# Loading the later batches of x by indirect DMAs from GpSimd instead of plain DMAs from the SP queue

## The chip, the core and the metric

The kernel runs on one core of one Trainium2 chip. The metric is the device time of one execution in microseconds (us). Before the change it is 558.41 us, the median of three runs (557.39 to 559.28).

The engines are named as the profile names them: PE is TensorE, DVE is VectorE, ACT is ScalarE, POOL is GpSimd and SP is SyncE. Each engine works through its own list of instructions in order. They meet only through semaphores: `then_inc` raises one, `wait_ge` holds the engine until it has reached a value.

## The reference

The program is one layer: cross attention with a decay mask and no softmax, then a mixture of experts. Cut to what matters:

```
x:   (4, 512, 256) float32          ctx: (4, 512, 256) float32
q = xpos(layernorm(x) @ Wq)         k = xpos_inverse(ctx @ Wk)        v = ctx @ Wv
x = x + ((q @ k^T) * decay_mask) @ v
n = layernorm(x)
w, chosen = top 8 of softmax(n @ router_w + router_b) over 64 experts
x = x + sum over experts of w_e * (silu(n @ w1_e + b1_e) @ w2_e + b2_e)
      + two shared MLPs of 512 hidden units
```

## The kernel before

The kernel has two stages. The attention stage runs once for each of the four batches (b = 0 to 3, 512 rows each, held as LT = 4 tiles of 128 rows). The expert stage then runs over two halves of 1024 rows; each half passes 40 chunks of 128 hidden units. Every large product is done three times with operands split in a high and a low part (`three`, lines 187 to 189). All of x stays in one SBUF tile, `x_sb`, of 128 partitions x 16 tiles x 256 numbers, and results are added into it.

The order of the work is written out by hand in the list of each engine. For the start of the kernel these matter:

- SP issues all loads (lines 213 to 245): x of batch 0 in two parts, the weights of K and Q, the context of batch 0, the identity matrix, x of batch 1 (`load_x(1)`), the weights of V, the two rotation tables, context 1, small things, and later x of batch 2, context 2, x of batch 3 and context 3. Before context 2 SP waits for `s_cTlo0` and before context 3 for `s_cTlo`. The expert weights follow behind that.
- DVE takes the statistics of batch 0 (`stats_of`, line 708), the low parts of the weights, the split of context 0 (lines 843 and 845), the statistics of batch 1 (it waits for `s_x[1]`, line 846), then rotates K and Q of batch 0, combines q (`combine_q0`, lines 819 and 820), and does three small things (`rw`, `sb2s`, `b2_hilo`, lines 856 to 860) ahead of `decayed(0, 0)` (line 752). The statistics of batches 2 and 3 come after `decayed` of batches 0 and 1.
- POOL's list at the start is: two memsets (lines 964 and 965), `scale_shift(0)` (1/sqrt of the variance by a power, line 973, and the shift, line 975), the low part of V's weights (`w_lo[2]`, line 1007), `scale_shift(1)`, `combine_k(0)` (lines 993 and 994), `ctx_lo(1)` (line 998), and then the loop over batches with `scale_shift(2)` as its first step. Later POOL also issues plain DMAs (`cw_store`, line 1003, and stores of the output, line 1029).
- ACT normalises (line 563) a batch after its `scale_shift`.
- PE warms up on zeros (line 392), transposes the normalised batch 0 (line 294), projects K and Q of batch 0, then V (it waits for `s_wvlo`, which `w_lo[2]` raises), and transposes batch 1. Then comes the loop: `scores(0, 0)` waits for `s_q0` and for `s_k` of `combine_k(0)` (lines 407 to 411), `scores(0, 1)` follows, and `project_q(1)` waits for `s_sc`, which `decayed(0, 0)` raises (line 309).

Of the kernel before, what the change touches and what calls it, by code (L numbers as in the profile page):

```python
# [24 lines left out]
P = 128  # L25
# [5 lines left out]
def build(nc, x, ctxT, wqkv, router_w, router_b, w_ffn, b1T, b2, sb2T, ident, table_q, table_k, decay, out):  # L31
    _, BT, D = x.shape
# [6 lines left out]
    LT = L // P  # L39
# [11 lines left out]
    with ExitStack() as st:  # L51
        def sb(name, shape, dt=F32):
            return st.enter_context(nc.sbuf_tensor(name, shape, dt))

        def sem(name):
            return st.enter_context(nc.semaphore(name))
# [7 lines left out]
        x_sb = sb("x_sb", [P, BT, D])  # L64
# [30 lines left out]
        mv = sb("mv", [P, 2, LT, 2])  # L95
        veps = sb("veps", [P, 2, LT])
        zeros = sc[:, 0:D]
        neg_mean = sb("neg_mean", [P, 2, LT])
        minus_half = sb("minus_half", [P, LT])
        rstd = sb("rstd", [P, 2, LT])  # L100
# [41 lines left out]

        s_whi, s_wlo, s_wvlo, s_rwhi, s_rwlo = sem("s_whi"), sem("s_wlo"), sem("s_wvlo"), sem("s_rwhi"), sem("s_rwlo")
        s_mh, s_sb2s, s_zeros = sem("s_mh"), sem("s_sb2s"), sem("s_zeros")
        s_b2hi, s_b2hilo = sem("s_b2hi"), sem("s_b2hilo")


# [62 lines left out]

        @block.sync
        def _(sp):
            def load_x(b):
                sp.dma_start(x_sb[:, b * LT:(b + 1) * LT, :], x[:, b * LT:(b + 1) * LT, :]).then_inc(s_x[b], 16)

            def load_w(i):
                sp.dma_start(w_raw[:, i], wqkv[:, i]).then_inc(s_w[i], 16)

            for i in range(2):
                rows = slice(i * LT // 2, (i + 1) * LT // 2)  # L220
                sp.dma_start(x_sb[:, rows, :], x[:, rows, :]).then_inc(s_x0[i], 16)
            load_w(1)
            load_w(0)
            sp.dma_start(cT[:, 0], ctxT[0]).then_inc(s_ctx[0], 16)
            sp.dma_start(id_sb[:], ident).then_inc(s_ident, 16)
            load_x(1)
            load_w(2)
            sp.dma_start(tabk_sb[:], table_k).then_inc(s_tabk, 16)
            sp.dma_start(tabq_sb[:], table_q).then_inc(s_tabq, 16)
            sp.dma_start(cT[:, 1], ctxT[1]).then_inc(s_ctx[1], 16)  # L230
            sp.dma_start(decay_sb[:], decay).then_inc(s_decay, 16)
            sp.dma_start(rw_raw[:], router_w).then_inc(s_rw, 16)
            sp.dma_start(rb_sb[:], router_b.partition_broadcast(P)).then_inc(s_rb, 16)
            for i in range(NBLK):
                sp.dma_start(b1_sb[:, i], b1T).then_inc(s_small, 16)
            sp.dma_start(sb2_sb[:], sb2T).then_inc(s_small, 16)
            for i in range(2):
                sp.dma_start(b2_raw[i * E:(i + 1) * E, :], b2).then_inc(s_small, 16)
            for b in range(2, B):
                load_x(b)  # L240
                if b == 2:
                    sp.wait_ge(s_cTlo0, 1)
                else:
                    sp.wait_ge(s_cTlo, b - 2)
                sp.dma_start(cT[:, b % 2], ctxT[b]).then_inc(s_ctx[b], 16)

            def load_w1(c, slot):
                sp.dma_start(w1_raw[:, slot], w_ffn[bass.ds(c, 1), :, 0:KT * P]
                             .rearrange("o p (k h) -> p (o k) h", k=KT)).then_inc(s_w1in[slot], 16)

            def step(half, i, first, shared):
                for slot in range(2):
                    c = i * 2 + slot
                    g = c + half * CHUNKS

                    ahead = (c + 1) % CHUNKS if isinstance(c, int) else c + 1
                    if not (half and isinstance(c, int) and c == CHUNKS - 1):
                        if not (half == 0 and first and slot == 0):
                            sp.wait_ge(s_w1lo, g)
                        load_w1(ahead, 1 - slot)  # L260
                    if not (first and half == 0):
                        sp.wait_ge(s_w2lo, g - 1)
                    sp.dma_start(w2_raw[:, slot], w_ffn[bass.ds(c, 1), :, KT * P:]
                                 .rearrange("o p n -> p (o n)")).then_inc(s_w2in[slot], 16)
                    if shared:
                        continue
                    if first and slot == 0:
                        for b in range(half * NBLK, (half + 1) * NBLK):
                            sp.wait_ge(s_cwout[b], 16)
                        if half == 0:  # L270
                            sp.wait_ge(s_k, B)
                    if not (first and half == 0):
                        sp.wait_ge(s_hcw, NBLK * (c + half * ROUTED - 1))
                    for e in range(2):
                        sp.dma_start(cwb[e * H:(e + 1) * H, slot, :],
                                     cw_dram[bass.ds(c * 2 + e, 1), half * HALF:(half + 1) * HALF]
                                     .broadcast_to([H, HALF])).then_inc(s_cwb[slot], 16)
            load_w1(0, 0)
            for half in range(2):
                over_chunks(sp, half, step)  # L280
            for i in range(NBLK * BANKS, 2 * NBLK * BANKS):
                sp.wait_ge(s_y, i + 1)
                rows = slice(i * TILES, (i + 1) * TILES)
                sp.dma_start(out[:, rows], x_sb[:, rows]).then_inc(s_store[1], 16)
            sp.wait_ge(s_store[1], 16 * NBLK * BANKS)
# [414 lines left out]
        def _(dve):  # L700
# [142 lines left out]
            dve.tensor_copy(cT_hi[:], cT[:, 0]).then_inc(s_cThi0, 1)  # L843
            dve.wait_ge(s_cThi0, 1)
            dve.tensor_tensor(cT_lo[:], cT[:, 0], f32(cT_hi[:]), ALU.subtract).then_inc(s_cTlo0, 1)
            dve.wait_ge(s_x[1], 16)
            stats_of(1, *rows_1)
            x_lo(0, ps[2])
            dve.wait_ge(s_tabk, 16)
# [13 lines left out]
            for b in range(B):  # L863
                decayed(b, 0)
                decayed(b, 1)
                if b + 2 < B:
                    dve.wait_ge(s_x[b + 2], 16)
                    stats_of(b + 2, *rows_1)
                if 2 <= b < B - 1:
                    route_2(b - 2)  # L870
                if b + 1 < B:
                    rotate_q(b + 1)
                if b >= 1:
                    x2_lo(b - 1)
                if b == B - 1:
                    cw_rest(b - 2, ps[1][:, 1, :])
                if b + 1 < B:
                    rotate_k(b + 1)
                if b == 1:
                    w1_rest(0, 1)  # L880
                    w1_rest(1, 2)
                    w2_rest(0, 1)
                attended(b)
                if b == B - 1:
                    attended_stats(b)
                if 2 <= b < B - 1:
                    cw_rest(b - 2, ps[2][:, 1, :])
                if b >= 1:
                    route_0(b - 1)
                if b < B - 1:  # L890
                    if b >= 1:
                        route_1(b - 1)
                    if b + 2 < B:
                        x_lo(b + 2, ps[1])
                    attended_stats(b)
                if b == B - 2:
                    route_2(b - 1)
# [65 lines left out]
        def _(pool):  # L963
            pool.memset(zeros[:], 0.0).then_inc(s_zeros, 1)
            pool.memset(minus_half[:], -0.5).then_inc(s_mh, 1)
            pool.wait_ge(s_mh, 1)

            def scale_shift(b, which, s_ve, s_used, s_rs, s_shift):

                pool.wait_ge(s_ve, b + 1)  # L970
                if b >= 1:
                    pool.wait_ge(s_used, LT * b)
                pool.tensor_tensor(rstd[:, which, :], veps[:, which, :], minus_half[:], ALU.pow).then_inc(s_rs, 1)
                pool.wait_ge(s_rs, b + 1)
                pool.tensor_tensor(shift[:, which, :], neg_mean[:, which, :], rstd[:, which, :],  # L975
                                   ALU.mult).then_inc(s_shift, 1)
# [11 lines left out]
            def combine_k(b):  # L988

                pool.wait_ge(s_rotk, b + 1)  # L990
                if b >= 1:
                    pool.wait_ge(s_ps, 2 * b)
                pool.tensor_tensor(k_[:, 0, :], rot_k[0][:, 0, :], rot_k[1][:, 1, :], ALU.subtract)
                pool.tensor_tensor(k_[:, 1, :], rot_k[0][:, 1, :], rot_k[1][:, 0, :], ALU.add).then_inc(s_k, 1)
# [8 lines left out]
                pool.dma_start(cw_dram[:, b * L:(b + 1) * L], cwT[:, b % 2]).then_inc(s_cwout[b], 16)  # L1003

            scale_shift(0, *rows_1)
            pool.wait_ge(s_whi, 3)
            pool.tensor_tensor(w_lo[:, 2], w_raw[:, 2], f32(w_hi[:, 2]), ALU.subtract).then_inc(s_wvlo, 1)
            scale_shift(1, *rows_1)
            combine_k(0)
            ctx_lo(1)  # L1010
            for b in range(B):
# [97 lines left out]
```

## Time and profile before

| | |
|---|---|
| median of 3 runs | 558.41 us |
| profiled execution, first to last instruction (span) | 555.1 us |
| PE busy | 546.1 us (98%) |
| DVE, ACT, POOL busy | 340.7, 297.4, 40.4 us |
| POOL instructions that count as busy | 46 |
| mean DMA traffic | 115 GB/s |

The page gives no time of its own for the profiled execution beside its span. The span is 3.3 us under the median of the runs, which is what lies around the first and the last instruction.

A busy PE is not a PE at its peak, since ends of matmuls are modelled. The chain of waits is followed back from the last instruction, and shows which work set the end. Instructions that issue a DMA from SP stand in the timeline as SPq; their length is the time to issue and not the transfer.

### The profile page before, as it was taken

The page shows a single profiled execution, that of the slowest core. Times are in us where ns is not written, and L with a number is a line of the kernel's source. Part 1 is how long each engine was busy: PE and PEld are TensorE (multiplying, and loading weights), DVE is VectorE, ACT ScalarE, POOL GpSimd, SP SyncE. Part 2 cuts the span into 40 slices and gives each one's busy share as a digit, 9 for nine tenths or more (in the row PEclk, how much of TensorE's full clock was granted, in tenths as well). Part 3 has the DMA queues.
Part 4 walks back from the last instruction along what each step waited for, and adds up shares of the span by engine and source line. Part 5 has one row for each costly group of instructions (what it writes and reads, how often), then busy time and mean ns, then how long its engine had stood idle before and what let it go on. Part 6 is the DMA issues. An engine that isn't in the chain of part 4 may idle for free.

```text
span 555.1 us, 8929 instructions
## 1 busy us (share of the span) xinstructions
PE 546.1 (98%) x2468; PEld 443.2 (80%) x2468; DVE 340.7 (61%) x685; ACT 297.4 (54%) x549; POOL 40.4 (7%) x46
## 2 busy tenths in 40 slices
PE   8899999999999999999999999999999999999996
PEld 6687888788888888888888878888888888888885
DVE  6877887765656565656573375565656565654343
ACT  4425324465656565656585655565656565656552
POOL 2445342000000000000000000000000000000000
PEclk9999999999999999999999999999999999999999
DMA  8500004445554555554311075555465545441102
GB/s 306 180 21 1 1 11 103 126 123 144 140 149 135 148 136 151 133 153 131 88 46 57 21 217 162 152 131 156 127 155 128 162 121 161 124 131 47 48 11 76
DMA packets 37535, 63.99 MB, mean 115 GB/s; under 512 B 5648, under 2 KB 26512, under 8 KB 37520
## 3 DMA queue, kind: packets, MB, share of 16 engines
q1 hardware_dynamic: 37040, 62.22, 41.1%
q0 software_dynamic: 480, 1.57, 0.9%
q8 instruction: 8, 0.13, 0.1%
q14 instruction: 7, 0.06, 0.0%
HBM read 61.16 MB, written 2.62 MB: 115 GB/s over the span
## 4 chain that ended last, share of the span: by engine, by line
PE 95%; DVE 2%; DMA 1%; issue 1%; ACT 1%; POOL 0%; DVEq 0%; SPq 0%; ACTq 0%; POOLq 0%
PE ps L187 29%; PE ps L189 29%; PE ps L188 29%; PE ps L347 3%; PE ps L336 2%; PE ps L375 1%; DMA x_sb<-in_x 1%; PE ps L363 1%; PE ps L466 1%; PE ps L465 1%; PE ps L377 0%; ACT xn L563 0%; DVE x_sb L905 0%; PE ps L385 0%; PE ps L478 0%
## 5 line engine op out<-in xcount | busy, mean ns | idle before, releaser
L657 ACT ACTIVATE h<-ps,b_sb 128x512 f32<-128x512 f32 x160 | 110.0, 689 | 143.8 <-PE ps L189 143.7
L921 DVE TENSOR_TENSOR h<-h,cwb 128x512 f32<-128x512 f32 x128 | 88.4, 692 | 123.9 <-ACT h L657 123.9
L187 PE MATMUL ps<-xn_lo,w_hi 128*128 128x512 f32 x320 | 126.4, 395 | 0.0
L189 PE MATMUL ps<-xn_hi,w_hi 128*128 128x512 f32 x320 | 126.4, 395 | 0.0
L188 PE MATMUL ps<-xn_hi,w_lo 128*128 128x512 f32 x320 | 126.0, 394 | 0.0
L187 PE MATMUL ps<-h_lo,w_hi 128*128 128x512 f32 x320 | 125.3, 392 | 0.0
L188 PE MATMUL ps<-h_hi,w_lo 128*128 128x512 f32 x320 | 124.9, 390 | 0.0
L189 PE MATMUL ps<-h_hi,w_hi 128*128 128x512 f32 x320 | 124.9, 390 | 0.0
L933 DVE TENSOR_TENSOR h_lo<-h,h_hi 128x512 fp32r<-128x512 f32 x160 | 103.0, 684 | 8.5 <-ACT h_hi L671 7.4
L671 ACT CAST h_hi<-h 128x512 fp32r<-128x512 f32 x160 | 94.5, 622 | 1.9 <-DVE h L921 1.9
L187 PEld LDWEIGHTS ps<-h_lo,w_hi 128*128 128x128 f32 x320 | 60.1, 188 | 14.3 <-issue 0.7
L189 PEld LDWEIGHTS ps<-xn_hi,w_hi 128*128 128x128 f32 x320 | 60.0, 188 | 14.3
L188 PEld LDWEIGHTS ps<-xn_hi,w_lo 128*128 128x128 f32 x320 | 60.1, 188 | 14.2
L187 PEld LDWEIGHTS ps<-xn_lo,w_hi 128*128 128x128 f32 x320 | 60.1, 188 | 13.6 <-issue 0.2
L188 PEld LDWEIGHTS ps<-h_hi,w_lo 128*128 128x128 f32 x320 | 60.1, 188 | 12.9
L189 PEld LDWEIGHTS ps<-h_hi,w_hi 128*128 128x128 f32 x320 | 60.1, 188 | 12.9
L598 ACT CAST w_hi<-w_raw 128x256 fp32r<-128x256 f32 x80 | 32.6, 407 | 48.5 <-PE ps L189 48.5
L833 DVE TENSOR_TENSOR w_lo<-w_raw,w_hi 128x256 fp32r<-128x256 f32 x80 | 34.5, 433 | 36.3 <-ACT w_hi L594 36.3
L837 DVE TENSOR_TENSOR w_lo<-w_raw,w_hi 128x256 fp32r<-128x256 f32 x80 | 35.1, 438 | 13.7 <-ACT w_hi L598 8.3
L594 ACT CAST w_hi<-w_raw 128x256 fp32r<-128x256 f32 x80 | 31.6, 396 | 0.0
L563 ACT ACTIVATE xn<-x_sb,shift,rstd 128x256 f32<-128x256 f32 x28 | 14.5, 590 | 13.8 <-POOL shift L975 13.7
L1003 POOL DMA_DIRECT2D cw_by_expert<-cwT x4 | 2.4, 612 | 225.0 <-ACT cwT L586 225.0
(104 smaller groups left out, 409.6 us busy)
## 6 DMA issues: line engine op xcount, KB each, us to landing
cwb<-cw_by_expert SPq DMA_DIRECT2D x128, 256.0 KB, 3.9
w_raw<-in_w_ffn SPq DMA_DIRECT2D x160, 128.0 KB, 3.3
cT<-in_ctxT SPq DMA_DIRECT2D x4, 512.0 KB, 6.9
x_sb<-in_x SPq DMA_DIRECT2D x3, 512.0 KB, 7.7
out_rows<-x_sb POOLq DMA_DIRECT2D x2, 512.0 KB, 4.3
out_rows<-x_sb SPq DMA_DIRECT2D x4, 256.0 KB, 2.2
w_raw<-in_wqkv SPq DMA_DIRECT2D x3, 256.0 KB, 4.1
x_sb<-in_x SPq DMA_DIRECT2D x2, 256.0 KB, 3.3
```

Source lines behind the costliest of these rows:

```text
L187: pe.matmul(dst, l_hi, r_lo, start=first, stop=False)
L188: pe.matmul(dst, l_lo, r_hi, start=False, stop=False)
L189: return pe.matmul(dst, l_hi, r_hi, start=False, stop=last)
L347: last = pe.matmul(ps[3][:, t // 2, (t % 2) * D:(t % 2 + 1) * D], sc[:, at:at + P], v[:, m, :], start=m == 0, stop=m == t)
L594: act.copy(w1_hi[:, slot], w1_raw[:, slot]).then_inc(s_w1hi, 1)
L598: act.copy(w2_hi[:, slot], w2_raw[:, slot]).then_inc(s_w2hi, 1)
L657: act.activation(h[:, slot, n], ps[slot][:, n, :], ACT.Silu, bias=b1_sb[:, n, bass.ds(c, 1)]).then_inc(s_silu, 1)
L671: act.copy(h_hi[:, slot, n], h[:, slot, n]).then_inc(s_hhi, 1)
L833: dve.tensor_tensor(w1_lo[:, slot], w1_raw[:, slot], f32(w1_hi[:, slot]), ALU.subtract).then_inc(s_w1lo, 1)
L837: dve.tensor_tensor(w2_lo[:, slot], w2_raw[:, slot], f32(w2_hi[:, slot]), ALU.subtract).then_inc(s_w2lo, 1)
L921: dve.tensor_tensor(h[:, slot, n], h[:, slot, n], cwb[:, slot, n * BLK:(n + 1) * BLK], ALU.mult).then_inc(s_hcw, 1)
L933: dve.tensor_tensor(h_lo[:, slot, n], h[:, slot, n], f32(h_hi[:, slot, n]), ALU.subtract).then_inc(s_hlo, 1)
```

## The change

A list of row numbers is made on POOL (`iota`: partition p, column t holds 16 p + t), and x of batches 1, 2 and 3 is fetched by POOL with indirect DMAs, one for each tile of 128 rows. Each moves 128 rows of 1 KB (128 KB), where a plain load moved 128 rows of 4 KB (512 KB) at once. The SP queue no longer issues its three loads of 512 KB. The first four indirect DMAs stand ahead of `scale_shift(0)`, the next four between it and `w_lo[2]`, the last four between `scale_shift(1)` and `combine_k(0)`. DVE waits for four increments of 16 where it waited for one.

```diff
+        x_row = sb("x_row", [P, BT], mybir.dt.uint32)
...
-            def load_x(b):
-                sp.dma_start(x_sb[:, b * LT:(b + 1) * LT, :], x[:, b * LT:(b + 1) * LT, :]).then_inc(s_x[b], 16)
...
-            load_x(1)
             load_w(2)
...
             for b in range(2, B):
-                load_x(b)
                 if b == 2:
...
-            dve.wait_ge(s_x[1], 16)
+            dve.wait_ge(s_x[1], 16 * LT)
...
-                    dve.wait_ge(s_x[b + 2], 16)
+                    dve.wait_ge(s_x[b + 2], 16 * LT)
...
             pool.wait_ge(s_mh, 1)
 
+            pool.iota(x_row[:], [[1, BT]], base=0, channel_multiplier=BT).then_inc(s_xrow, 1)
+            pool.wait_ge(s_xrow, 1)
+
+            def gather_x(b):
+                for t in range(b * LT, (b + 1) * LT):
+                    pool.indirect_dma_start(x_sb[:, t, :], None, x.rearrange("p t d -> (p t) d"),
+                                            bass.IndirectOffsetOnAxis(x_row[:, t:t + 1], 0)).then_inc(s_x[b], 16)
+
+            gather_x(1)
...
             scale_shift(0, *rows_1)
+            gather_x(2)
             pool.wait_ge(s_whi, 3)
             pool.tensor_tensor(w_lo[:, 2], w_raw[:, 2], f32(w_hi[:, 2]), ALU.subtract).then_inc(s_wvlo, 1)
             scale_shift(1, *rows_1)
+            gather_x(3)
             combine_k(0)
             ctx_lo(1)
```

## Rows read from the trace of the kernel before

**Rows 1.** The page: busy time, and shares of the chain that ended last.

```profile
PE 546.1 (98%) x2468; PEld 443.2 (80%) x2468; DVE 340.7 (61%) x685; ACT 297.4 (54%) x549; POOL 40.4 (7%) x46
PE 95%; DVE 2%; DMA 1%; issue 1%; ACT 1%; POOL 0%; DVEq 0%; SPq 0%; ACTq 0%; POOLq 0%
```

**Rows 2.** Chain of waits, 0 to 46 us: start, us, what.

```profile
6.49 1.34 POOL rstd L973
...
22.50 1.11 DVE rw L856
...
25.31 1.16 DVE sc L752 x2
...
41.07 4.31 PE ps L336 x16
45.42 0.47 PE ps L187
```

**Rows 3.** Timeline of POOL: start, us, engine, line, operation, out<-in, count [idle before].

```profile
1.00 0.10 POOL L965 MEMSET minus_half<- 128x4 f32 x1
6.49 1.33 POOL L973 TENSOR_TENSOR rstd<-veps,minus_half 128x4 f32<-128x4 f32 x1 [5.40 <-DVE veps L714]
7.91 0.19 POOL L975 TENSOR_TENSOR shift<-neg_mean,rstd 128x4 f32<-128x4 f32 x1
12.35 1.28 POOL L1007 TENSOR_TENSOR w_lo<-w_raw,w_hi 128x512 fp32r<-128x512 f32 x1 [4.25 <-ACT w_hi L544]
13.59 1.01 POOL L973 TENSOR_TENSOR rstd<-veps,minus_half 128x4 f32<-128x4 f32 x1
14.68 0.20 POOL L975 TENSOR_TENSOR shift<-neg_mean,rstd 128x4 f32<-128x4 f32 x1
16.02 1.30 POOL L993 TENSOR_TENSOR h<-cwb 128x512 f32<-128x512 f32 x1 [1.13 <-DVE cwb L730]
17.28 1.30 POOL L994 TENSOR_TENSOR h<-cwb 128x512 f32<-128x512 f32 x1
22.26 2.35 POOL L998 TENSOR_TENSOR cT_lo<-cT,cT_hi 128x1024 fp32r<-128x1024 f32 x1 [3.69 <-ACT cT_hi L549]
```

**Rows 4.** Timeline of POOL after 310 us: its plain DMAs.

```profile
318.07 1.12 POOL L1003 DMA_DIRECT2D cw_by_expert<-cwT  x2 [220.94 <-ACT cwT L586]
327.50 0.57 POOL L1029 DMA_DIRECT2D out_rows<-x_sb  x1 [8.30 <-DVE x_sb L905]
```

**Rows 5.** Timeline of PE, DVE and ACT, 8 to 27 us.

```profile
8.17 0.69 DVE L843 CAST cT_hi<-cT 128x1024 fp32r<-128x1024 f32 x1 [0.60 <-DMA cT<-in_ctxT]
10.04 1.40 DVE L708 BATCH_NORM_STATS2 stats<-x_sb 128x6 f32<-128x256 f32 x4
10.46 0.48 PE L187 MATMUL ps<-cT_lo,w_hi 128*128 128x512 f32 x1
16.24 0.28 PE L187 MATMUL ps<-w_lo,cT_hi 128*128 128x256 f32 x1
14.92 2.08 ACT L563 ACTIVATE xn<-x_sb,shift,rstd 128x256 f32<-128x256 f32 x4 [2.64 <-POOL shift L975]
19.12 1.03 PE L294 MATMUL ps<-id_sb,xn 128*128 128x128 f32 x8
20.25 4.58 PE L336 MATMUL ps<-h 128*128 128x512 f32 x16
22.42 2.34 DVE L856 TENSOR_TENSOR rw<-rw_raw,rw 128x128 fp32r<-128x128 f32 x1
26.61 0.47 PE L187 MATMUL ps<-xT_lo,w_hi 128*128 128x512 f32 x1 [1.78 <-DVE sc L752]
```

**Rows 6.** Timeline of DVE: first `decayed` of batch 1 and statistics of batches 2 and 3.

```profile
26.92 1.39 DVE L708 BATCH_NORM_STATS2 stats<-x_sb 128x6 f32<-128x256 f32 x4
44.12 1.16 DVE L752 TENSOR_TENSOR sc<-ps,decay_sb 128x512 f32<-128x512 f32 x2 [2.32 <-PE ps L336]
```

**Rows 7.** Busy time by windows: window, length, five engines, PEclk, DMA share, GB/s.

```profile
3.00:6.00 3.00, 3.00 (x9) 2.43 (x8) 1.82 (x8) 0.42 (x1) 0.00 (x0) 1.00 0.96 312
24.80:26.60 1.80, 0.03 (x1) 0.02 (x1) 1.74 (x5) 0.00 (x0) 0.00 (x0) 1.00 0.52 162
```

More of the change, by code:

```diff
@@ L144, in build @@
         s_mh, s_sb2s, s_zeros = sem("s_mh"), sem("s_sb2s"), sem("s_zeros")
+        s_xrow = sem("s_xrow")
         s_b2hi, s_b2hilo = sem("s_b2hi"), sem("s_b2hilo")
```

## The prediction

> **What bounds the kernel now.** I read the page first. PE is busy for 98% of the span and has 95% of the chain that ended last; POOL is busy for 7% [rows 1]. So a microsecond that PE loses at the start is not won back: behind it lie some 500 us of matmuls in line. A microsecond that POOL loses costs nothing until somebody on PE's path waits for it. The whole question is therefore local: which POOL instructions of the first 25 us have a reader on the chain, and how late can each be.
>
> I read the chain of waits next, from 0 to 46 us, and then the timelines of POOL, PE and DVE over the same stretch. In the chain POOL stands once, with `rstd` of batch 0 at 6.49 [rows 2]. POOL sat idle for 5.40 us before it, waiting for DVE's variance [rows 3]. Later `combine_k(0)` is done at 17.28 + 1.30 = 18.6, while the scores that read it start at 20.25, held by q from DVE [rows 3, 5]. Behind the scores the chain does not run through PE either: `project_q(1)` starts at 26.61, after a wait for `decayed(0, 0)`, which DVE began at 25.31 because its small operation `rw` took 2.34 us beside POOL's `cT_lo` [rows 2, 3, 5]. From 24.8 to 26.6 PE was all but idle [rows 7].
>
> **What goes from the SP queue.** Three issues of about half a microsecond. Everything behind them is issued that much earlier, but nobody on the chain waits for those transfers: batch 1's statistics began at 10.04 directly behind other DVE work, and the statistics of batch 2 at 26.92 without a wait [rows 5, 6]. The one transfer behind which the early chain nearly stands is context 0 (DVE began at 8.17 after waiting for it [rows 5]), and it is ahead of `load_x(1)` in the queue. I cost the removal at nothing. What hides it is DVE's and PE's own work.
>
> **What comes to POOL, and its price.** The trace of before shows no indirect DMA and no iota. A plain DMA costs POOL 0.56 us (two in 1.12), and 0.57 for one over 128 partitions [rows 4]. That is the low end for c, the time of one indirect DMA on POOL, if the list is free. To read the list is at least an operation on a tiny tile, 0.20 like `shift`, which makes 0.76. To make 128 addresses one by one in software is work like the power in `rstd`, whose 1.01 is the dearest price of a tiny tile; with all of it c = 0.56 + 0.20 + 1.01, about 1.8 [rows 3]. I take half of that last term: c = 0.56 + 0.20 + 0.5, rounded to 1.3, nearer to the middle than to either end because each address is computed but no power is taken. The iota writes 16 columns: between the memset's 0.10 and the 0.31 by which the first `rstd` (1.33) exceeded the next (1.01), plus hand-overs [rows 3]. The last memset ends at 1.10, so I let the first indirect DMA start at 1.8 (estimate, 1.5 to 2.5).
>
> **POOL's list with c = 1.3.** All times are on the profiled execution.
> - First four: 1.8 + 5.2 = 7.0. `scale_shift(0)` was ready at 6.49, so it is 0.5 late; it takes 1.6 (6.49 to 8.10 [rows 3]) and ends at 8.6. This 0.5 is on the chain, through ACT's normalisation to PE.
> - Second four: 8.6 + 5.2 = 13.8. `w_lo[2]` 1.28: 15.1, in place of 13.6. Its reader, `project_v(0)`, began at 16.24 and comes no earlier now [rows 5]. `scale_shift(1)` 1.3: 16.4, in place of 14.9. ACT's normalisation takes 2.08 and then ends at 18.5; its transposes began at 19.12 [rows 5]. Both are covered.
> - Third four: 16.4 + 5.2 = 21.6. `combine_k(0)` 2.56: 24.2, in place of 18.6. This one is not covered. The scores of batch 0 wait for it, so they start at 24.3 and not at 20.25. Behind them, on DVE, stands `decayed(0, 0)`, and behind that `project_q(1)`.
> - From scores to the next projection takes 45.42 - 41.07 = 4.35 where nothing else holds it, as in batch 1, where `decayed` did wait for PE [rows 2, 6]. So `project_q(1)` starts at 24.3 + 4.35 = 28.65, in place of 26.61: 2.0 us late.
> - The 0.5 of the first step is not added; it lies inside this wait. The idle 1.8 us of before [rows 7] pays for part of the 5.6 by which k is late.
> - `ctx_lo(1)` follows at 24.2 and ends at 26.6. Its reader `project_k(1)` comes behind `project_q(1)`, and 28.65 is past that. On DVE, `rw` and the two small operations have two operands in SBUF and may be held in turn by `combine_k` and `ctx_lo`, as `rw` was before. Held until 26.6, they free `decayed(0, 0)` at about 27.1 and `project_q(1)` at 28.4, still inside the wait.
>
> In one line: k is ready at 1.8 + 1.6 + 1.3 + 1.3 + 2.6 + 12 c = 8.6 + 12 c, and what PE loses is 12 c - 13.6, with the small hand-over taken in. It is nothing up to c = 1.13, 2.0 at 1.3, 4.4 at 1.5, 8.0 at 1.8. Each tenth of c is 1.2 us.
>
> **What it does to transfers.** The 1.5 MB is the same, in rows of 1 KB in place of 4 KB, now beside the SP queue instead of in it. The queue ran at 312 GB/s from 3 to 6 us with the DMA engines 96% busy [rows 7]. Batch 1's 512 KB used to come behind context 0; now it competes with it. If all of it goes ahead, context 0 lands 512 KB / 312 GB/s = 1.7 us later; at the pace of POOL (128 KB per 1.3 us, begun near 3 us) I expect about three quarters, 1.2 us. `cT_lo` then ends 1.2 later, and `project_k(0)`, at 10.46 [rows 5] paced by transposes, starts up to 1 us late. Alone that would cost 1 us; under the forecast it lies inside the wait for k, so it adds nothing.
>
> A rule of the Trainium skill speaks against the change here: DMA: Bandwidth & Descriptors, "Issuing engines are not separate DMA queues", says that DMAs from several engines share the same 16 DMA engines and save only issue time. The windows agree, in that one queue alone kept them 96% busy.
>
> **The rivals.**
> 1. *POOL's work stays covered* (not slower). If c is at or under 1.13, k is ready before 22.15 and `decayed(0, 0)` stays held where it was. For it: twelve plain DMAs would be 6.7 us, and POOL had 5.40 + 4.25 + 1.13 + 3.69 us of idle time in that stretch [rows 3]. Against it: the list. What is left is 0 to 1 us by context 0: 558.4 to 559.4.
> 2. *Dearer indirect DMAs, or a first one that costs extra* (slower). At c = 1.5 to 1.8 the sum gives 4.4 to 8.0: 562.8 to 566.4. For it: software per row. The only sign of a first-time cost is the 0.3 us of the first `rstd`. The Trainium skill, GPSIMD Engine Reference, "Instruction dispatch", gives about 6 us for the first call of freshly loaded code; no row here shows that, and by it the sum would be 8 us instead of 2.
> 3. *The clock of PE falls* (slower). The longest stretch without matmuls after the warm-up in which the granted clock stayed at 1.00 (2.4 GHz) is 1.8 us [rows 7]; in the forecast PE stands still from about 20.7 to 24.3. If the clock fell to 1.2 GHz, the 4.35 from scores to projection would come close to doubling, which is 3 to 4.3 us more: 564 to 565. It decides from gaps that the trace of before doesn't show.
> 4. *A collision goes away* (faster). `rw` lost over 2 us beside `cT_lo`. If POOL's new order moved the two apart while c stays near 0.8, `decayed(0, 0)` could start when `scores(0, 0)` is through, at 20.25 + 3.05 = 23.3 (44.12 - 41.07 is that 3.05 [rows 2, 6]) and not at 25.31: 2.0 us won, 556.4. Against it: `cT_lo` waits for ACT and not for POOL's list (3.69 [rows 3]), so the two still meet.
>
> A change that does nothing is not a rival of its own: if the compiler kept the order, the twelve instructions run where they stand.
>
> **How the numbers follow.** The span moves from 555.1 to 557.1 and the time from 558.4 to 560.4. Chances: the forecast's case (c from 1.13 to 1.5, 558.5 to 562.8) 0.36, of which 0.24 lies above 560.1; rival 1 0.32; rival 2 0.20; rival 3 0.08; rival 4 0.04. A measurement of this kernel can tell about 0.3% (1.7 us) from no change. Faster by over 0.3%: 0.04. Slower by over 0.3%: 0.24 + 0.20 + 0.08 = 0.52. Within: 0.44. The range runs from 557.5, which takes rival 1 with the scatter of the runs, to 567.5, which takes c = 1.8 and a late start; outside are rival 4 and a large first-time cost.
>
> **What would show it.** In the timeline of POOL of the changed kernel: four indirect DMAs before `rstd` of batch 0 and whether it starts later than 6.49; the length c of each; the end of `combine_k(0)`, by my line 8.6 + 12 c; scores of batch 0 waiting for POOL and not for DVE; `project_q(1)` 4.35 us after the scores start; and the same distance between the kernels everywhere behind it. Context 0 should land after 8.17. If `combine_k(0)` ends before 22 and the time still grew, the transfers did it; if c is near 1.3 and the time is equal, some cover that I don't see was left.

## The result, and the profile after

The changed kernel takes 561.7 us (median of 6 runs, 560.72 to 562.23) against 557.35 for the kernel before in the same session (6 runs): the ratio is 1.0062, 95% interval 1.0045 to 1.0078. Beside two experiments later it came out at 1.0064 (1.0039 to 1.0088). It is slower, by 4.35 us by the medians and 3.5 by the ratio, where 2.0 was forecast. Six in ten executions of the kernel before took 556.8 to 557.9 us and the others 558.3 to 560.4, most of these at a slightly lower clock of PE, so medians and ratios move with how many of the longer ones a sample holds.

The profiled execution took 560.72 us, with a span of 558.9. So 1.8 us lie around a span, not the 3.3 that stand ahead of the prediction; the profiled execution of before (555.1) must have taken about 556.9, one of its quickest. Span against span the loss is 3.8 us.

All of it is made in the first 31 us. `project_q(1)` starts at 30.32 where it started at 26.61 [rows 5], 3.7 later. `project_q(2)` starts at 49.15 where it started at 45.42 [rows 2], 3.7 later again, and PE is busy 65.49 us of the window from 34 to 100 us in both.

The timeline of POOL (start, us, engine, line, operation; what answers to [rows 3]):

```profile
1.16 0.14 POOL L965 IOTA x_row<- 128x16 uint32 x1
1.71 1.19 POOL L970 DMA_INDIRECT x_sb<-in_x,x_row  x1 [0.40 <-POOL x_row L965]
3.20 0.98 POOL L970 DMA_INDIRECT x_sb<-in_x,x_row  x1 [0.30 <-issue]
4.48 0.95 POOL L970 DMA_INDIRECT x_sb<-in_x,x_row  x1 [0.30 <-issue]
5.73 0.95 POOL L970 DMA_INDIRECT x_sb<-in_x,x_row  x1 [0.30 <-issue]
6.76 1.22 POOL L980 TENSOR_TENSOR rstd<-veps,minus_half 128x4 f32<-128x4 f32 x1
...
9.91 1.65 POOL L970 DMA_INDIRECT x_sb<-in_x,x_row  x1 [0.30 <-issue]
...
14.08 1.30 POOL L1015 TENSOR_TENSOR w_lo<-w_raw,w_hi 128x512 fp32r<-128x512 f32 x1
...
21.86 1.29 POOL L1000 TENSOR_TENSOR h<-cwb 128x512 f32<-128x512 f32 x1
23.13 1.27 POOL L1001 TENSOR_TENSOR h<-cwb 128x512 f32<-128x512 f32 x1
```

Most of the indirect DMAs cost 0.95 us and a gap of 0.30 before the next: 1.25 from start to start. `combine_k(0)` ends at 23.13 + 1.27 = 24.4; the prediction said 24.2. This half of it was right.

But the scores didn't wait for k. They wait for q, which is later still. Single rows of the timeline of DVE and PE show how (they answer to [rows 5]):

```profile
8.79 0.69 DVE L840 CAST cT_hi<-cT 128x1024 fp32r<-128x1024 f32 x1 [0.56 <-DMA cT<-in_ctxT]
12.63 1.41 DVE L705 BATCH_NORM_STATS2 stats<-x_sb 128x6 f32<-128x256 f32 x4 [1.89 <-DMA x_sb<-in_x,x_row]
14.49 0.93 DVE L710 TENSOR_SCALAR neg_mean<-mv 128x4 f32<-128x4 f32 x1
15.41 1.21 DVE L722 TENSOR_TENSOR xT_lo<-ps,xT_hi 128x1024 fp32r<-128x1024 f32 x1
16.76 0.47 PE L189 MATMUL ps<-xT_lo,w_hi 128*128 128x512 f32 x1 [1.30 <-DVE xT_lo L722]
22.27 2.69 DVE L816 TENSOR_TENSOR h<-outT 128x512 f32<-128x512 f32 x1
24.88 0.68 DVE L817 TENSOR_TENSOR h<-outT 128x512 f32<-128x512 f32 x1
25.61 4.58 PE L333 MATMUL ps<-h 128*128 128x512 f32 x16 [2.09 <-DVE h L817]
30.32 0.47 PE L189 MATMUL ps<-xT_lo,w_hi 128*128 128x512 f32 x1
```

Batch 1 lands so late that its statistics start at 12.63 instead of 10.04. Behind them in DVE's list stands `x_lo(0)`, which has nothing to do with batch 1 but feeds the projection of Q of batch 0. `neg_mean` then takes 0.93 us beside POOL's `w_lo` (14.08 to 15.38). Later the first half of `combine_q0` (line 816) takes 2.69 us: both its operands are in SBUF, and POOL's `combine_k` runs from 21.86 to 24.40 next to it; the second half takes 0.68. So q is ready at 25.56, 1.2 us after k.

The chain of waits says the same in three lines: start, us, what.

```profile
5.73 6.88 DMA x_sb<-in_x,x_row
...
15.49 1.14 DVE xT_lo L722
...
22.27 2.69 DVE h L816
```

And the windows (length, busy time of PE, PEld, DVE, ACT and POOL, then PEclk, DMA share, GB/s) show the granted clock of PE (1.00 is its 2.4 GHz level, 0.50 its 1.2 GHz level). It was 1.00 all along before, and here it fell:

```profile
9.00:12.00 3.00, 2.50 (x11) 1.77 (x12) 1.71 (x2) 2.47 (x5) 2.39 (x3) 0.82 1.03 339
12.00:15.00 3.00, 3.00 (x10) 2.35 (x9) 2.30 (x9) 0.46 (x1) 2.67 (x3) 0.61 1.06 402
```

The fall follows on a standstill of PE from the end of the warm-up at 7.16 to the transposes at 9.45, which waited for the identity matrix and for ACT. Not all of that standstill comes from the change: before, the same 20 warm-up products took 6.91 us and not 6.06 and ended at 8.02, so PE stood for 0.86. With an edit that touches nothing before 20 us they also took 6.23 (the last experiment below).

### The profile page after: what moved, and what is told of

It is laid out like the page before. It is cut to its first block, busy times and chain, and to the rows that moved or that the text cites. A ratio compares the mean times of both kernels' runs of the same rounds, so it can differ in the third digit from the quotient of the medians.

```text
span 558.9 us, 8938 instructions
## 1 busy us (share of the span) xinstructions
PE 547.3 (98%) x2468; PEld 444.3 (80%) x2468; DVE 343.1 (61%) x685; ACT 297.4 (53%) x549; POOL 53.3 (10%) x59
## 4 chain that ended last, share of the span: by engine, by line
PE 94%; DVE 3%; DMA 1%; POOL 1%; issue 0%; DVEq 0%; POOLq 0%
PE ps L189 29%; PE ps L191 28%; PE ps L190 28%; PE ps L333 3%; PE ps L344 3%; DMA x_sb<-in_x,x_row 1%; PE ps L372 1%; PE ps L360 1%; PE ps L463 1%; POOL x_sb L970 1%; PE ps L462 1%; DVE h L816 0%; PE ps L374 0%; DVE outT L727 0%; DVE x_sb L902 0%
## 5 line engine op out<-in xcount | busy, mean ns | idle before, releaser
L189 PE MATMUL ps<-h_lo,w_hi 128*128 128x512 f32 x320 | 127.2, 398 | 0.0
```

The source lines that it names most:

```text
L189: pe.matmul(dst, l_hi, r_lo, start=first, stop=False)
```

## The experiments

Two theories were set against each other. P is the prediction's: POOL's list makes k late, and that is the loss. L came from the trace of after: the late landing of batch 1 holds DVE in order, and q is late. Ratios are to the kernel before on the same chip, with 95% intervals.

**x_lo(0) ahead of the wait for batch 1.**

```diff
-            dve.wait_ge(s_x[1], 16 * LT)
-            stats_of(1, *rows_1)
             x_lo(0, ps[2])
+            dve.wait_ge(s_x[1], 16 * LT)
+            stats_of(1, *rows_1)
```

> The changed kernel, with one step of DVE moved: the low part of x of batch 0 (x_lo(0)) goes ahead of the wait for x of batch 1 and its statistics. Theory L (the loss is DVE standing in order behind the late landing of batch 1): Q of batch 0 is projected from about 15.3 us in place of 16.76, q is ready near 22 in place of 25.6, and k, at 24.4, is then what the scores wait for; they start near 24.5 and the time falls by about 1.1 us against the changed kernel, to 3.4 - 1.1 = 2.6 us over the kernel before by the spans (3.7 - 1.1). Theory P (the prediction's own: the loss is POOL's list making k late): k at 24.4 already set the start, so nothing moves; 3.7 us over the kernel before.

(The first of its two differences should read 3.7 - 1.1, as the second does.)

Measured: 561.83 us, ratio 1.0057 (1.0037 to 1.0077). No gain to speak of, which looks like P. The timeline tells otherwise:

```profile
20.47 0.68 DVE L817 TENSOR_TENSOR h<-outT 128x512 f32<-128x512 f32 x1
24.63 6.72 PE L333 MATMUL ps<-h 128*128 128x512 f32 x16 [4.48 <-POOL h L1001]
31.48 0.47 PE L189 MATMUL ps<-xT_lo,w_hi 128*128 128x512 f32 x1
```

The window:

```profile
25.00:29.00 4.00, 4.00 (x6) 1.64 (x6) 2.43 (x3) 0.00 (x0) 1.78 (x1) 0.50 0.30 68
```

q was ready at 21.15 and the scores started at 24.63, 1.0 us earlier than in the changed kernel, held by k: that part of L came true. But PE had stood still for 4.48 us, and the scores then ran at a granted clock of 0.50, the 1.2 GHz level: 6.72 us instead of 4.58. The clock took back what q had won, and more. Neither theory had this; the prediction had it as rival 3.

**Only batch 1 by indirect DMAs.** Batches 2 and 3 are `load_x(b)` on SP again, `gather_x(2)` and `gather_x(3)` are gone.

> The changed kernel, with only batch 1 fetched by indirect DMAs; batches 2 and 3 are plain loads on the SP queue again. Theory L: x of batch 1 still lands near 12.6, q is still late; combine_k is done by 21.5, out of the way of combine_q0, which then takes 0.69 and not 2.69 for its first half; scores start near 23.6 and the time is 1.7 us over the kernel before, about 2 us under the changed one. Theory P: k is in time, so the kernel runs like the kernel before, within 0.3 us.

Measured: 559.49 us, ratio 1.0028 (1.0013 to 1.0043). Predicted by L, 1.7 us over before, and not by P. `combine_q0`'s first half took 0.69, and k was ready at 20.45, long before q, so k is out of the loss here. The four indirect DMAs alone cost 1.7 us, and the next experiment shows that it is by the late q.

These rows are from an execution of 560.95 us, one of the four longer ones (eight took 559.2 to 559.8), and in it the clock fell at a second place: PE stood still for 2.21 us ahead of the projection of Q, and ran it at the low level. So the scores started at 24.12, where L had 23.6.

```profile
15.70 0.47 PE L189 MATMUL ps<-xT_lo,w_hi 128*128 128x512 f32 x1 [2.21 <-DVE xT_lo L726]
24.12 4.58 PE L337 MATMUL ps<-h 128*128 128x512 f32 x16
```

The window:

```profile
15.00:20.00 5.00, 4.30 (x12) 3.42 (x13) 2.82 (x3) 2.07 (x4) 2.82 (x4) 0.66 0.83 303
```

**Both edits together.**

> Both edits of the two runs before: only batch 1 by indirect DMAs, and x_lo(0) on DVE ahead of the wait for it. Theory L: neither q nor k is late by much (scores near 21.8), project_q(1) near 26.6 to 27; 0 to 0.4 us over the kernel before. Theory P says 0 as well. If it stays above 1 us, a third cause is there, the transfers of context 0 and of the identity matrix or the granted clock.

Measured: 557.30 us, ratio 0.9990 (0.9975 to 1.0005), no different from the kernel before. With the late landing taken out of q's way and k in time, nothing of the loss is left. q was still 1.2 us later than before (21.38 against 20.19), but that is paid by the wait for `decayed(0, 0)`, which PE had anyway: 0.70 us of it are left of 1.78, and `project_q(1)` starts at 26.72 against 26.61. This also prices the push that the loads of context 0 and of the identity matrix get: it is covered.

**Batch 1 plain, batches 2 and 3 by indirect DMAs.**

> The changed kernel, with batch 1 as a plain load in its old place on the SP queue and only batches 2 and 3 by indirect DMAs. Theory L: the statistics of batch 1 start near 10 again, q is in time at 20.2; k is done at about 23.7, the scores start at 23.8 and project_q(1) near 28.3: 1.7 us over the kernel before, 2 us under the changed one. Theory P: k comes only 0.7 us earlier than in the changed kernel (24.4 to 23.7), since scale_shift(0) was hardly held by the first four; 3.0 us over the kernel before.

Measured: 562.87 us, ratio 1.0075 (1.0056 to 1.0095): slower, where L had 1.7 us over the kernel before and P 3.0. Both theories missed it, since both took the clock as given. q is in time at 20.1, k comes at 23.52, and after 3.61 us of standstill:

```profile
23.66 6.25 PE L337 MATMUL ps<-h 128*128 128x512 f32 x16 [3.61 <-POOL h L1003]
```

Its window:

```profile
25.00:29.00 4.00, 4.00 (x9) 2.19 (x8) 1.73 (x4) 0.00 (x0) 0.82 (x1) 0.59 0.53 165
```

The profiled execution of this kernel (560.42 us) was its quickest. Five of seven took 562.4 to 563.1, with a mean granted clock of 0.992 or 0.993 instead of 0.995 or 0.996, so the clock was low for longer in them. Where, no trace shows.

**The same two kernels with PE kept busy.** Between the transposes of batch 1 and the first scores PE multiplies zeros into a bank that nobody reads then:

```diff
             transpose_x(1, ps[1])
+            for _ in range(FILLERS):
+                pe.matmul(ps[2][:, 0, 0:D], zeros[:, 0:P], zeros[:], start=True, stop=True)
```

To the kernel with `x_lo(0)` ahead, nine of them:

> The kernel of e1_xlo_first, with nine more products of zeros (128x256 columns, as in the warm-up) on PE between the transposes of batch 1 and the first scores, into a PSUM bank that nobody reads then. In e1 PE stood still for 4.48 us there and the scores then ran at a granted clock of 0.50, 6.72 us for what takes 4.58 at 1.00. Theory C (q's and k's lateness was cured by 1.1 us in e1 but the clock took 2.1 back): with PE kept busy the clock stays at 1.00, the scores start at 24.6 as in e1, and project_q(1) comes at 24.6 + 4.7 = 29.3 in place of 31.48: 2.1 us under e1, 1 us under the changed kernel, 2.7 over the kernel before. Rival: the long scores have another cause (the reads of k just behind POOL's write); then the time stays that of e1 or is longer by the extra products.

Measured: 559.90 us, ratio 1.0044 (1.0028 to 1.0061), 1.9 us under the same kernel without them. That was measured on another chip; the profiled spans, 560.0 and 558.1, also give 1.9, while the ratios, with their wide intervals, give 0.7. To the kernel with batch 1 plain, eight:

> The kernel of e4_plain_1 (batch 1 plain on the SP queue, batches 2 and 3 by indirect DMAs) with eight extra products of zeros on PE before the first scores. It leaves the prediction's own term alone: k late by POOL's list, without the late landing of batch 1 and without the fall of the clock. The scores start at 23.7 as in e4; with the clock at 1.00 project_q(1) comes at 23.7 + 4.7 = 28.4 in place of 30.04: 1.8 us over the kernel before, where e4 was 2.5 to 5 over. If it stays where e4 was, the clock was not the cause there.

Measured: 559.61 us, ratio 1.0029 (1.0012 to 1.0046), 1.9 us over the kernel before where 1.8 was expected, and 3.3 under the same kernel without them. That 1.9 is so near to 1.8 is partly luck: in the profiled execution k was ready at 24.31 and not at 23.7, `project_q(1)` came at 29.14 and not at 28.4, and the span is 2.6 over. In both kernels the granted clock is 1.00 throughout and the scores take 4.55 us, so it was the clock, and not the reading of k close behind POOL's write, that made them long. This is the second:

```profile
20.05 3.62 PE L406 MATMUL ps<-sc 128*128 128x256 f32 x16
24.45 4.55 PE L338 MATMUL ps<-h 128*128 128x512 f32 x16 [0.78 <-POOL h L1006]
29.14 0.47 PE L190 MATMUL ps<-xT_lo,w_hi 128*128 128x512 f32 x1
```

So the fall of the clock is shown, and so is the prediction's own term. With eight indirect DMAs and nothing else, k is late and costs about 2 us (1.9 by the medians, 0.7 to 2.6 by the interval, 2.5 in the profile). The Trainium skill, TensorE: Matmul & The Clock Gate, "Loop structure matters more than you think", gives a long wait for a DMA between matmuls as the pattern in which the clock falls. Here the wait was for POOL, and these rows agree: 6.72 us against 4.55 for the same scores.

**A longer warm-up.** 14 products of zeros in the place of 10, on the changed kernel as it is.

> The changed kernel with 14 products of zeros in the warm-up of PE in place of 10. In the changed kernel PE stood still from 7.16 to 9.45 and the first projections ran at a granted clock of 0.50 until 14.4. If that is covered (PE then waited 1.30 us for DVE's xT_lo anyway), the clock stays up, the projections of K end 1.2 us or so earlier, PE waits longer for xT_lo, and the time is that of the changed kernel within 0.3 us. If the low clock is part of the loss, it is 1 us or more faster than the changed kernel.

Measured: 562.27 us, ratio 1.0076 (1.0053 to 1.0099), against 561.80 and 1.0064 for the changed kernel beside it:

> The changed kernel once more, as it is, beside the other two on one chip. All theories say 3.4 to 4.3 us over the kernel before, as measured; it is the base line for e10 and e11.

No gain, and 0.5 us more where at most 0.3 was expected. The low clock of the early projections was covered: the projection of Q starts at 16.65 against 16.76, when DVE's `xT_lo` is there. But the clock wasn't saved, it fell one step later. PE now stood for 2.75 us waiting for `xT_lo` with its projections of K done early, and the projection of Q ran slowly:

```profile
15.00:20.00 5.00, 3.35 (x8) 2.65 (x9) 3.76 (x5) 2.08 (x4) 3.96 (x6) 0.68 0.77 240
```

Its timeline of DVE and PE:

```profile
16.65 0.59 PE L189 MATMUL ps<-xT_lo,w_hi 128*128 128x512 f32 x1 [2.75 <-DVE xT_lo L722]
21.33 2.35 DVE L727 TENSOR_TENSOR outT<-ps,tabq_sb 128x1024 f32<-128x1024 f32 x2 [2.57 <-PE ps L191]
31.42 0.47 PE L189 MATMUL ps<-xT_lo,w_hi 128*128 128x512 f32 x1 [1.31 <-DVE sc L749]
```

All six of its runs took 562.2 to 562.8. The changed kernel has three runs at 560.4 to 560.7, two of them the profiled ones, and nine at 561.6 to 562.2. That in those nine the clock falls at this second place fits the numbers: their mean granted clock (0.995 to 0.997) is no lower than that of the three, and it did fall there in the kernel with only batch 1 by indirect DMAs. But it isn't shown, since none of the nine was profiled.

**Why batch 1 lands late: holding back the SP queue.**

```diff
+            sp.wait_ge(s_x[1], 16 * LT)
             load_w(2)
```

> The changed kernel, where SP waits for all of batch 1 before it issues the weights of V and what follows in its queue. It is a look at the landing and not a version. Theory L1 (POOL's pace and the rows of 1 KB make the landing late): the last of the four, issued at 5.73, lands near 12.6 as before. Theory L2 (the SP queue's backlog does): it lands 2 to 3 us after its issue is through, by 9.5, and the statistics of batch 1 follow the split of context 0 without a wait. In time nothing is gained in either case, since k is still at 24.4 and the weights of V and the tables come late.

Measured: 561.0 us in its one run, no clear gain, as said: k was ready at 24.15, PE stood still for 4.07 us, and the granted clock was 0.57 from 25 to 29 us. The landing is what was asked. In the changed kernel the POOL queue (q0) moved 0.53 MB between 5 and 13 us and the SP queue (q1) 2.37. Here the traffic from 5 to 13 us, in 40 slices of 0.2 us, is over at 8.8:

```profile
GB/s 338 379 359 400 389 389 328 471 389 379 384 446 412 333 382 307 164 184 102 0 0 0 0 0 0 0 41 113 82 174 236 277 328 440 440 266 307 389 471 410
```

SP, which waited for all of batch 1, issues again at 9.39, and the statistics of batch 1 follow on DVE without a wait:

```profile
9.39 0.33 SPq L216 DMA_DIRECT2D w_raw<-in_wqkv  x1
10.13 1.40 DVE L706 BATCH_NORM_STATS2 stats<-x_sb 128x6 f32<-128x256 f32 x4
```

The same four indirect DMAs, issued at the same times, landed 3.2 us earlier, by the engine that waited for them (SP at 9.39, against DVE at 12.63). Rows of 1 KB and POOL's pace are not what made them late; the share that they get beside the SP queue's backlog is.

**Twelve plain DMAs from POOL.**

```diff
-                    pool.indirect_dma_start(x_sb[:, t, :], None, x.rearrange("p t d -> (p t) d"),
-                                            bass.IndirectOffsetOnAxis(x_row[:, t:t + 1], 0)).then_inc(s_x[b], 16)
+                    pool.dma_start(x_sb[:, t, :], x[:, t, :]).then_inc(s_x[b], 16)
```

> The changed kernel, with its twelve indirect DMAs made plain DMAs of the same 128 KB from POOL in the same places. A plain one took POOL 0.56 us in the kernel before, against 0.95 and a gap of 0.30 for an indirect one. Then the first four are through by 4.5 us, combine_k(0) is done by about 19, and k is in time. Theory L1 (batch 1 lands late because POOL issues it late and piecemeal): it lands by 10.5, and the time is 0 to 0.5 us over the kernel before. Theory L2 (it lands late because the SP queue's backlog takes the DMA engines, whoever issues and when): the statistics of batch 1 still start after 11.5, and the time is 1.5 to 2 us over the kernel before.

Measured: 559.33 us, ratio 1.0032 (1.0021 to 1.0042). Time and start of the statistics (12.37) are those of L2, the way is neither's. POOL issued four in 2.30 us, ahead of most of the queue, and pushed the rest back: batch 0's second half, the identity matrix and context 0.

```profile
1.63 2.30 POOL L970 DMA_DIRECT2D x_sb<-in_x  x4 [0.32 <-POOL x_row L965]
5.76 0.76 DVE L705 BATCH_NORM_STATS2 stats<-x_sb 128x6 f32<-128x256 f32 x2 [1.07 <-DMA x_sb<-in_x]
10.50 0.69 DVE L840 CAST cT_hi<-cT 128x1024 fp32r<-128x1024 f32 x1 [1.70 <-DMA cT<-in_ctxT]
12.37 1.40 DVE L705 BATCH_NORM_STATS2 stats<-x_sb 128x6 f32<-128x256 f32 x4
```

Batch 1 no longer held DVE, since its statistics followed `cT_lo` without a wait; context 0 did, at 10.50 instead of 8.17. The profiled execution (561.81) was slower than the others (559.0 to 560.3) and had the clock at 0.50 from 12 to 15 us, so how the typical execution loses its 2 us is not shown. Making the twelve indirect costs 2.4 us beside twelve plain ones by the medians (561.7 against 559.3) and 1.7 by the ratios, and the plain ones are still 2 us over three loads on the SP queue.

**The collision in the kernel before.** Rival 4 priced what `rw` lost beside `cT_lo`. In the kernel before, `rw`, `sb2s` and `b2_hilo` were moved behind `decayed(0, 1)`:

```diff
-            dve.wait_ge(s_rwhi, 1)
-            dve.tensor_tensor(rw[:, :, 1, :], rw_raw[:], f32(rw[:, :, 0, :]), ALU.subtract).then_inc(s_rwlo, 1)
...
                 decayed(b, 1)
+                if b == 0:
+                    dve.wait_ge(s_rwhi, 1)
+                    dve.tensor_tensor(rw[:, :, 1, :], rw_raw[:], f32(rw[:, :, 0, :]), ALU.subtract).then_inc(s_rwlo, 1)
...
```

> The kernel before, with DVE's three small operations (rw, sb2s, b2_hilo) moved from ahead of decayed(0, 0) to behind decayed(0, 1). This prices rival 4 of the prediction, the collision of rw with POOL's cT_lo. If that collision is what held decayed(0, 0) to 25.31: it starts when the scores are through, near 23.5, and project_q(1) at 24.7 to 25.0 in place of 26.61, 1.6 to 1.9 us faster than the kernel before (ratio 0.997). If something else stood behind it (the split of context 1, the weights from SP), the gain is under 0.5 us.

Measured: 555.59 us, ratio 0.9972 (0.9955 to 0.9990): the quickest of all, 1.7 us under the kernel before, span 553.7.

```profile
23.84 1.83 DVE L752 TENSOR_TENSOR sc<-ps,decay_sb 128x512 f32<-128x512 f32 x4 [1.16 <-PE ps L336]
25.14 0.47 PE L187 MATMUL ps<-xT_lo,w_hi 128*128 128x512 f32 x1
25.59 0.28 DVE L862 TENSOR_TENSOR rw<-rw_raw,rw 128x128 fp32r<-128x128 f32 x1
```

`rw` takes 0.28 us out of POOL's way, against 2.34 in it [rows 5], and `project_q(1)` starts 1.5 us earlier.

## Why the prediction was right in its direction and short in its size

- *The removal from the SP queue at nothing*: nothing was seen to be won by it, but no run took the loads away alone.
- *c = 1.3 and the line 8.6 + 12 c*: right. c was 1.25, and with the measured c the line gives 23.6 against 24.4; the rest is mostly two indirect DMAs beside DVE's split of context 0, which took 1.15 and 1.65. That c came out so close is in part luck: no row stood behind taking half of the term for the addresses, and the 0.30 between two of them wasn't thought of. The iota, 0.14, was cheaper than thought, and `scale_shift(0)` started 0.3 late and not 0.5.
- *k late costs 2.0*: right as a mechanism. Alone and with the clock held up it cost 1.9 by the medians and 2.5 in the profile.
- *4.35 from the start of the scores to `project_q(1)`*: too short. It was read in batch 1, whose scores take 4.31 [rows 2]; those of batch 0 take 4.58 [rows 5]. The distance was 4.71 here (25.61 to 30.32), and 4.71 and 4.69 in the kernels without `rw` ahead and with batch 1 plain and eight fillers.
- *"nobody on the chain waits for those transfers", of x of batch 1 and its statistics*: this step failed. It was read where the load came in time and DVE didn't wait. "Both are covered" then looked at `w_lo[2]`, `scale_shift(1)` and ACT's normalisation, all of which did have slack. The prediction didn't look at what stands behind the wait in DVE's own list. It spoke of batch 1 competing with context 0, and worked out what context 0 loses and not when batch 1 arrives. In the trace the landing took 6.88 us from issue, the statistics were 2.6 us late, and with `neg_mean` held by POOL `x_lo(0)` was 3.4 late.
- *k's lateness covers everything else*: failed for the same reason. q took 2.0 us more beside `combine_k`, for a total of 5.4, against k's 5.8 that was 4.1 past the old start of the scores (24.4 against 20.25). q won by 1.2. The same collision had been seen at `rw` and was not looked for at `combine_q0`. The 1.7 us for which `decayed(0, 0)` had held PE before pays for a part: 5.4 - 1.7 = 3.7.
- *Context 0 up to 1.2 us later, inside the wait*: it was 0.6 later, and covered.
- *Rival 3, the clock*: right as a mechanism, with 3 to 4.3 as its price; in the two kernels in which it was undone it was 1.9 and 3.3 by the medians, and the scores alone took 2.1 and 1.7 longer in the profiles. In the changed kernel the late q had its good side: PE's waits were spread, the gap ahead of the scores was 2.09, and their clock stayed at 1.00.
- *Rival 4*: its price of 2.0 was 1.5 when paid out by another edit; the change itself doesn't bring it.

`project_q(1)` was forecast for 28.65 and came at 30.32, 1.7 later: the scores started 1.3 later than forecast (25.61 against 24.3), by q, and the distance behind them was 0.4 longer. The rest, between 3.7 us in the profile and 4.1 to 4.4 in the medians, is, if the above holds, the place at which the clock falls.

So the time lies within the forecast's case (558.5 to 562.8), but not by the case's way alone. In the changed kernel q set the start of the scores and k did not. k alone, with the clock up, took 559.6 us with batch 1 plain and 559.9 with `x_lo(0)` ahead. That the measured time fell into the case as well is luck as far as q goes.

## What to carry to other kernels

When a load is moved to another queue, work out when its bytes arrive there beside the backlog of the old queue, and then read the list of the engine that waits for it: what is held is whatever stands behind the wait, here the Q projection of another batch. Two causes that are each enough by themselves (q late, k late) hide each other, so undoing one of them may show nothing; undo them singly and together. And look at the granted clock before an experiment that shows no gain is read as "not the cause".

## What the runs showed of the hardware that I had not expected

- An indirect DMA over 128 rows of 1 KB took POOL 0.95 us and 0.30 of a gap to the next; four plain ones of the same 128 KB took 2.22 to 2.50 together, with no gap. An iota of 128x16 took 0.14.
- An indirect DMA that POOL began beside a DVE operation with two operands in SBUF took longer: 1.65 us beside `cT_lo` of context 0 in the changed kernel, and 1.25, 1.26 and 1.42 beside the second half of `combine_q0` in the kernels with `x_lo(0)` ahead, without and with fillers, and with SP held.
- After standstills of PE of 3.61, 4.07 and 4.48 us the granted clock was 0.59, 0.57 and 0.50 in the window from 25 to 29 us. After 2.09 and 2.12 us ahead of the scores it stayed at 1.00 in the two profiles of the changed kernel, though it fell in both after the 2.29 and 2.04 us behind the warm-up, and after 2.21 us ahead of the projection of Q in the kernel with only batch 1 by indirect DMAs. So the length of the standstill alone doesn't tell.
- Some DVE operations with two operands in SBUF were stretched to the end of the POOL operations beside them, or beyond: `rw`, 0.28 us alone, took 4.52 in the kernel with `x_lo(0)` ahead, beside the rest of `combine_k` and the whole of `cT_lo`.
